# First spline block fed from unscaled copies, with idle matmuls ahead of the first w transform

### What does this kernel compute?

```python
def _L1_conv_ref(x, grid, W):
    bases = _spline_bases(x, grid, SPLINE_ORDER)      # 12 knots, cubic
    return jnp.einsum('...ck,ck->...c', bases, W)
def _gn(v, G=16, eps=1e-5):
    g = v.reshape(B_, H_, W_, G, C_ // G)
    m = jnp.mean(g, axis=(1, 2, 4), keepdims=True)
    s = jnp.var(g, axis=(1, 2, 4), keepdims=True)
    return ((g - m) / jnp.sqrt(s + eps)).reshape(v.shape)
...
    x = x + _L0_conv_ref(_gn(x), ...)
    x = x + _L1_conv_ref(_gn(x), L1_conv_grid, L1_conv_W)
    x = x + _L2_conv_ref(_gn(x), L2_conv_W, L2_conv_b)
    x = x + _L3_conv_ref(_gn(x), L3_conv_W)
```

### What was edited?

Nine matmuls of the cleared tile `SG` follow layer 0's last sums; nothing reads their result. `back0` of the second pair stands ahead of the first pair's `turn`, and writes to two other banks. The first 512 columns of the first pair are replicated as soon as they lie in `XT`, unscaled. For these the clamp's bounds are put in raw units (`ends_raw`, `clamp_raw`), and the square takes the scale and the offset (`square_raw`), each with one instruction for either image of the pair; these 512 columns of `XT` are scaled after the first clamp. Three of the second pair's four sums stand between these clamps, and its turn, statistics and scaling stand later in the first block.

```diff
+            pe.wait_ge(s_cross, HALVES)
+            pe.wait_ge(keep.s_cleared, 2)
+            for n in range(WARM):                      # WARM = 9
+                pe.matmul(P_m[0][:, 0:512], keep.SG[:, 0, 0:128], keep.SG[:, 0:4, 0:128], start=True, stop=True)
...
+        def before_scaling(eng):
+            k, before, use = bank_of("turn", 0, 0)
+            eng.wait_ge(free[k], before + 1)
...
             load_images(sp, 1, (0, 1))
+            before_scaling(sp)
+            copies(sp, 0, 0, ON_SP, 0, 512, first_in[0])
             load(2)
             sp.wait_ge(s_tn, 2)
-            for b in range(4):
-                copies(sp, 0, 0, 6 if b == 0 else ON_SP, b * 512, 512, first_in[b])
+            for b in range(1, 4):
+                copies(sp, 0, 0, ON_SP, b * 512, 512, first_in[b])
...
+            before_scaling(pool)
+            copies(pool, 0, ON_SP, 16, 0, 512, first_pool[0])
             channel_root(0)
+            pool.wait_ge(s_middle, 2)
+            pool.wait_ge(s_rs1, 1)
+            pool.tensor_tensor(moved[:], middle[:], rstd1[:], ALU.mult).then_inc(s_offset, 1)
+            pool.wait_ge(s_offset, 1)
+            pool.tensor_tensor(offset[:], shut[:].unsqueeze(1).broadcast_to([128, PAIR, KG]),
+                               moved[:].unsqueeze(2).broadcast_to([128, PAIR, KG]), ALU.subtract).then_inc(s_offset, 1)
...
+            def square_raw(n):
+                act.wait_ge(s_w, n + 1)
+                act.wait_ge(s_offset, 2)
+                for d2 in range(PAIR):
+                    to, src = [t[n].rearrange("q (f d) -> q d f", d=PAIR)[:, d2] for t in (QK, WK)]
+                    ins = act.activation(to, src, ACT.Square, bias=offset[:, d2, n:n + 1], scale=rstd1[:, d2:d2 + 1])
+                ins.then_inc(s_q, 1)
...
             rows_back(1)
-            act.wait_ge(s_tn, 2)
-            copies(act, 0, 6, 11, 0, 512, first_in[0])
-            turned(1, (0, 1, 2, 3))
             for i in range(OP):
                 for n in range(TILES):
-                    square(i, n)
+                    if first(i) and n < KG:
+                        square_raw(n)
+                    else:
+                        square(i, n)
+                    if first(i) and n == KG - 1:
+                        turned(1, (0, 1, 2, 3))
...
+            def scale(i, lo, hi, sem):
+                xi = XT[i % 3][:, lo:hi].rearrange("q (w h d) -> q d w h", h=H, d=PAIR)
+                for d2 in range(PAIR):
+                    dve.tensor_scalar(xi[:, d2], xi[:, d2], middle[:, d2:d2 + 1], rstd1[:, d2:d2 + 1],
+                                      ALU.subtract, ALU.mult).then_inc(sem, 1)
+            def ends_raw():
+                each = [128, PAIR, 2, KG]
+                of = [t[:].unsqueeze(2).unsqueeze(3).broadcast_to(each) for t in (dev1, middle)]
+                dve.tensor_tensor(wide[:], keep.ends[:].unsqueeze(1).broadcast_to(each), of[0], ALU.mult).then_inc(s_raw, 1)
+                dve.wait_ge(s_raw, 1)
+                dve.tensor_tensor(bounds[:], wide[:], of[1], ALU.add).then_inc(s_raw, 1)
+            def clamp_raw(n):
+                if n == 0:
+                    copied(dve, 0, 0)
+                    dve.wait_ge(s_raw, 2)
+                for d2 in range(PAIR):
+                    to = WK[n].rearrange("q (w f d) -> q d w f", w=4, d=PAIR)[:, d2]
+                    ins = dve.tensor_scalar(to, TT[:, :, 0:512].rearrange("q w (f d) -> q d w f", d=PAIR)[:, d2],
+                                            bounds[:, d2, 0, n:n + 1], bounds[:, d2, 1, n:n + 1], ALU.max, ALU.min)
+                ins.then_inc(s_w, 1)
...
             variance1(0)
+            add_x1(1, (0,))
             scale_in(0)
-            add_x1(1, (0, 1, 2, 3))
-            for n in range(3):
-                clamp(0, n)
+            for n in range(KG):
+                clamp_raw(n)
+                if n == 0:
+                    scale(0, 0, 512, s_raw)
+                add_x1(1, (n + 1,))
+            clamp(0, 3)
+            clamp(0, 4)
+            add_spline(0, 0)
+            clamp(0, 5)
+            normalise(1)
+            clamp(0, 6)
+            deviations(1)
+            clamp(0, 7)
+            clamp(0, 8)
+            add_spline(0, 1)
+            variance1(1)
+            clamp(0, 9)
+            scale_in(1)
...
             back0(0)
             back0_w(0, (0, 1, 2, 3))
+            back0(1)
             turn(0, (0, 1, 2, 3))
-            back0(1)
+            back0_w(1, (0,))
             mean1_tensor(0)
             variance1_tensor(0)
-            back0_w(1, (0, 1, 2, 3))
-            turn(1, (0, 1, 2, 3))
-            back0(2)
+            back0_w(1, (1, 2, 3))
             for i in range(OP):
                 for n in range(TILES):
                     add_up(i, n)
+                    if first(i) and n == 1:
+                        turn(1, (0, 1, 2, 3))
+                    if first(i) and n == 2:
+                        back0(2)
...
-                    if n == 1 and not last(i):
+                    if n == (5 if first(i) else 1) and not last(i):
                         mean1_tensor(i + 1)
...
-                    if n == 2 and not last(i):
+                    if n == (6 if first(i) else 2) and not last(i):
                         variance1_tensor(i + 1)
```

More of the change, by code:

```diff
@@ L635, in phase_depth @@
         LATE = 4 * LAST
+        WARM = 9
         PARTS0 = [(kg, d2) for kg in range(4) for d2 in range(PAIR)]
@@ L891, in __init__ @@
         self.gk = pl.sb("gk", [128, KNOTS])
-        self.low, self.high, self.shut = [pl.sb(name, [128, KG]) for name in ("low", "high", "shut")]
+        self.ends, self.shut = pl.sb("ends", [128, 2, KG]), pl.sb("shut", [128, KG])
+        self.low, self.high = self.ends[:, 0], self.ends[:, 1]
         self.dc = pl.sb("dc", [128, 128])
@@ L1046, in spline_weights @@
                                                  self.far[rows, g:g + 1], ALU.mult, ALU.mult))
-        self.link(dve, dve.tensor_scalar(self.low[:], self.rel[:], 0.0, None, ALU.min))
-        self.link(dve, dve.tensor_scalar(self.high[:], self.rel[:], 0.0, None, ALU.max))
+        self.link(dve, dve.tensor_scalar(self.low, self.rel[:], 0.0, None, ALU.min))
+        self.link(dve, dve.tensor_scalar(self.high, self.rel[:], 0.0, None, ALU.max))
         self.link(dve, dve.tensor_scalar(self.shut[:], self.rel[:], -1.0, None, ALU.mult))
@@ L1090, in phase_images @@
         UB = pl.sb("ub", [128, PAIR, 256])
+        wide, bounds = [pl.sb(name, [128, PAIR, 2, KG]) for name in ("wide", "bounds")]
+        moved, offset = pl.sb("moved", [128, PAIR]), pl.sb("offset", [128, PAIR, KG])
         rstd1 = pl.sb("rs_ch", [128, PAIR])
@@ L1103, in phase_images @@
         s_x1 = pl.sem("x1")
-        s_bn1, s_ms1, s_vr1, s_pm1, s_mean1 = pl.sem("bn1s"), pl.sem("ms1s"), pl.sem("vr1s"), pl.sem("pm1s"), pl.sem("mean1s")
-        s_dv1, s_dd1, s_sv1, s_pv1 = pl.sem("dv1s"), pl.sem("dd1s"), pl.sem("sv1s"), pl.sem("pv1s")
+        s_bn1, s_ms1, s_vr1, s_pm1, s_less1 = pl.sem("bn1s"), pl.sem("ms1s"), pl.sem("vr1s"), pl.sem("pm1s"), pl.sem("less1s")
+        s_sv1, s_pv1 = pl.sem("sv1s"), pl.sem("pv1s")
         s_ve1, s_rs1, s_tn = pl.sem("ve1s"), pl.sem("rs1s"), pl.sem("tns")
-        s_dev1, s_middle, s_lines = pl.sem("dev1s"), pl.sem("middles"), pl.sem("lines")
+        s_raw, s_offset, s_back1, s_kept1 = pl.sem("raws"), pl.sem("offsets"), pl.sem("back1"), pl.sem("kept1")
+        s_middle, s_lines = pl.sem("middles"), pl.sem("lines")
         first_in, first_pool = [[pl.sem(f"{name}{b}") for b in range(4)] for name in ("first_in", "first_pool")]
@@ L1156, in phase_images @@
         assert OP == 4
-        TAKEN = [("back0", 0, 2), ("turn", 0, 4), ("back0", 1, 2), ("turn", 1, 4)]
+        TAKEN = [("back0", 0, 2), ("turn", 0, 4), ("turn", 1, 4)]
         for i in range(OP):
@@ L1217, in copied @@
             if i == 0:
-                eng.wait_ge(first_in[b], 16 * (11 if b == 0 else ON_SP))
-                eng.wait_ge(first_pool[b], 16 * (5 if b == 0 else 16 - ON_SP))
+                eng.wait_ge(first_in[b], 16 * ON_SP)
+                eng.wait_ge(first_pool[b], 16 * (16 - ON_SP))
             elif b % 2 == 0:
@@ L1370, in channel_root @@
                     pool.wait_ge(s_tn, 2 * i)
+                if i == 1:
+                    squared(pool, 0, KG - 1)
                 pool.tensor_tensor(rstd1[:], ve1[:], st.mhalf[:, 0, 0:PAIR], ALU.pow).then_inc(s_rs1, 1)
@@ L1389, in clear @@
                 pool.memset(four[:, u], 0.0).then_inc(s_clear, 1)
+            before_scaling(pool)
+            copies(pool, 0, ON_SP, 16, 0, 512, first_pool[0])
             channel_root(0)
+            pool.wait_ge(s_middle, 2)
[4 more added lines that the diff above has]
+                               moved[:].unsqueeze(2).broadcast_to([128, PAIR, KG]), ALU.subtract).then_inc(s_offset, 1)
             pool.wait_ge(s_tn, 2)
-            for b in range(4):
-                copies(pool, 0, 11 if b == 0 else ON_SP, 16, b * 512, 512, first_pool[b])
```

(60 more changed lines are left out.)

### What did one profiled run look like?

One profiled execution on the slowest core, in us unless ns is written; L12 is line 12 of the kernel. 1 busy time (PEld: TensorE's weight loads), 2 busy tenths in 40 slices (PEclk: granted clock), 3 DMA queues, 4 the chain that ended last, 5 costly groups with the idle time before them and its releaser, 6 DMA issues.

```text
span 837.6 us, 20601 instructions; the slowest of 8 cores (825.6 to 837.6 us)
## 1 busy us (share of the span) xinstructions
PE 641.4 (77%) x8743; PEld 426.3 (51%) x8743; DVE 533.0 (64%) x1078; ACT 281.9 (34%) x467; POOL 285.4 (34%) x318
## 2 busy tenths in 40 slices
PE   9998998897665665756667656567799988989677
PEld 5787877764342443433434323254245343557666
DVE  4987978599444586465566485437988697734214
ACT  3555555431100111101111101014868485823111
POOL 6898895699996000000000000006313224100000
PEclk9999999899678878868887668768999999999768
DMA  8999999299999999999999999637573435434453
GB/s 276 323 342 334 334 340 327 82 288 326 311 321 348 336 345 345 343 340 330 343 347 346 329 345 340 210 82 216 147 164 102 126 89 140 146 115 103 103 167 138
DMA packets 46998, 211.27 MB, mean 252 GB/s; under 512 B 16488, under 2 KB 27080, under 8 KB 33468
## 3 DMA queue, kind: packets, MB, share of 16 engines
q1 hardware_dynamic: 39750, 199.96, 73.7%
q0 software_dynamic: 2528, 6.25, 2.7%
q10 hardware_dynamic: 4630, 3.76, 1.5%
HBM read 183.22 MB, written 9.44 MB: 230 GB/s over the span
## 4 chain that ended last, share of the span: by engine, by line
DMA 34%; PE 25%; DVE 9%; issue 7%; SPq 2%; POOL 2%; ACT 1%; ACTq 0%; DVEq 0%; POOLq 0%
DMA O_four<-in_L_conv_w 19%; DMA L_w<-in_L_conv_w 13%; PE B_pm L842 6%; PE C_pu L1834 3%; PE C_pf L1841 3%; SPq L716 2%; PE L_pd L236 2%; DVE C_wk L1598 1%; POOL C_copies L1227 1%; PE C_pb L1798 1%; PE C_pa L1743 1%; PE C_pa L1783 1%; PE C_pa L1902 1%; PE C_pa L1864 1%; DVE O_four L1598 1%
## 5 line engine op out<-in xcount | busy, mean ns | idle before, releaser
L774 DVE TENSOR_TENSOR B_cross<-B_pm,L_diag 128x1024 f32<-128x1024 f32 x63 | 77.2, 1225 | 127.0 <-PE B_pm L842 125.5
L665 POOL DMA_DIRECT2D K_im<-K_y_last x2 | 1.4, 680 | 279.2 <-ACT K_y_last L742 279.2
L842 PE MATMUL B_pm<-L_w,B_sz 128*32 128x256 f32 x608 | 54.7, 520 | 43.7 <-DMA L_w<-in_L_conv_w 43.7
L842 PE MATMUL B_pm<-L_w,L_shared 128*32 128x256 f32 x608 | 52.5, 506 | 36.9 <-DMA L_w<-in_L_conv_w 34.4
L779 DVE TENSOR_REDUCE B_r<-B_cross 128x128 f32<-128x1024 f32 x63 | 76.9, 1220 | 2.2
L545 PE MATMUL A_ph<-A_fh,L_once 128*64 128x68 f32 x1664 | 65.1, 228 | 6.3 <-issue 4.4
L545 PEld LDWEIGHTS A_ph<-A_fh,L_once 128*64 128x64 f32 x1664 | 59.8, 140 | 15.5 <-issue 6.2
L1449 ACT ACTIVATE C_square<-C_wk,K_shut 128x2048 f32<-128x2048 f32 x32 | 63.1, 1994 | 7.3 <-DVE C_wk L1598 7.3
L236 PEld LDWEIGHTS L_pd<-L_fd,L_modes 64*128 64x128 f32 x512 | 57.7, 308 | 12.0 <-issue 11.3
L742 ACT ACTIVATE B_sz<-L_pd 32x256 f32<-32x256 f32 x64 | 23.9, 374 | 117.7 <-PE L_pd L236 116.3
L236 PE MATMUL L_pd<-L_fd,L_modes 64*128 64x128 f32 x512 | 61.3, 395 | 0.5 <-DVE L_modes L329 0.5
(11 more groups left out here) (217 smaller groups left out, 1261.0 us busy)
## 6 DMA issues: line engine op xcount, KB each, us to landing
L_w<-in_L_conv_w SPq DMA_DIRECT2D x34, 2048.0 KB, 27.8
O_four<-in_L_conv_w SPq DMA_DIRECT2D x22, 2048.0 KB, 27.6
L_once<-in_x SPq DMA_DIRECT2D x12, 1024.0 KB, 18.9
O_four<-in_x SPq DMA_DIRECT2D x10, 1024.0 KB, 18.6
L_w<-in_x SPq DMA_DIRECT2D x10, 1024.0 KB, 18.8
L_w<-in_L_conv_w SPq DMA_DIRECT2D x12, 512.0 KB, 19.6
C_copies<-C_xt SPq DMA_DIRECT2D x40, 128.0 KB, 4.1
O_four<-in_L_conv_w SPq DMA_DIRECT2D x8, 512.0 KB, 15.1
```

Source lines behind the costliest of these rows:

```text
L774: dve.tensor_tensor(cross[:], P_m[half][:, :].rearrange("p (n b) -> p n b", b=8), l0.diag[:].unsqueeze(1).broadcast_to([128, 128, 8]), ALU ...
L842: ins = pe.matmul(P_m[half][kg * 32:kg * 32 + 32, at:at + 256], SZ[kw % 2][:, 2 * half + k2, hh * 4 + kg, 2 * s:2 * s + 2] .rearrange("p r ...
```

### How long did it take before?

| | before |
|---|---|
| median of 3 runs | 841.53 us |
| profiled execution | 839.63 us |
| its span on the slowest core | 837.6 us |
| TensorE matmuls busy | 641.4 us (77%) |
| VectorE busy | 533.0 us (64%) |
| ScalarE busy | 281.9 us (34%) |
| GpSimd busy | 285.4 us (34%) |

### What was predicted before the run?

Layer 0's weights set the pace to about 544 us, then the first pair's chain, then nearly dense VectorE. A first clamp 6.2 us earlier, less 4.2 us of VectorE work, left 2.0 us: 839.5 us, range 835.8 to 844.3.

### Did it help?

New time over old: 1.0147, so slower.

| | before | changed |
|---|---|---|
| median of the runs | 842.03 us | 854.83 us |
| ratio | | 1.0147 (95%: 1.0113 to 1.018) |
| profiled execution | 839.63 us | 854.74 us |
| its span on the slowest core | 837.6 us (core 1) | 852.6 us (core 4) |
| TensorE matmuls / VectorE busy | 641.4 / 533.0 us | 658.1 / 533.9 us |

In some executions the cores of one die show a lower granted clock and the time is longer; the ratios leave these executions out and the medians do not, and the trace of the last experiment is of such an execution, so its positions are read from the cores of the other die, 4 to 7.

What follows compares the result with a forecast made beforehand.

Steps and rivals of the forecast that it cites:

- Idle matmuls bring the clock up, and the first w transform gets 2.4 us shorter: First pair's w transform on TensorE: from 6.64 us to about 4 us at full clock, sums ending some 2.4 us earlier.
- The second pair's h transform in front of the first turn delays that turn by 1.2 us: TensorE before the first turn: waiting for images and 2.2 us of back0 put its start near 561.1, not 559.91.
- The first pair's statistics, no longer behind the second pair's h transform, take 0.7 us less: After the first turn: statistics no longer queue behind back0, which regains some 0.7 us.
- Raw copies let the first clamp start 6.2 us earlier: First pair: copies issued during the statistics land near 571.5, so the first clamp begins near 571.3 instead of 577.54.
- VectorE takes 4.2 us of more work behind that point, and about as much idle time goes as comes back: Behind the first clamp: sums 3.1, scaling 0.5, split clamps 0.6 us; about 1.2 us of idle time goes and returns.
- Strongest way to the other side: the second pair's scaling comes about 6 us late, its copies take 10 us, and the kernel ends at 844.5 us: First block: scaling near 601 us, not 594.71; second block 3 us late; slower by over 0.2% had chance 0.26.

Runs made afterwards that it cites:

- the last experiment: Changed kernel with the 1 MB load behind the first pair's copies and the second pair's sums, turn, statistics and scaling placed as before the change: 839.52 us, 1.0029.

### Why was the prediction wrong?

The forecast was 839.5 us, 2 us faster, in a range of 835.8 to 844.3 us. Measured were 854.83 us against 842.03, a ratio of 1.0147. All positions below are in us from the start of layer 0's last product, medians over the cores.

**The main cause is the place given to the second pair's preparation in the first spline block.** Its turn moved behind the second addition and its scaling behind the tenth clamp. The scaling starts at 64.2 instead of 51.6, 12.6 us later, and nothing catches up: from there to the third pair's scaling it takes 36.4 us, 36.6 before, so the third pair is some 12 us late and the kernel about as much. Putting only the late statistics and scaling into the old kernel made it 1.0109 times as long (1.0062 to 1.0157), some 9 us of its 838.36. Putting the whole second pair back in the changed kernel, with the third pair's 1 MB load out of the way, brought it from 1.0147 to 1.0029 (1.0003 to 1.0054).

**The second cause is the third pair's loads in front of the copies.** The change issues the first quarter's raw copies ahead of these loads, so the 1 MB load leaves SyncE at 572.71 us, 1.8 us ahead of the second quarter's copies; before, it left 6.7 us ahead of any copy, at 563.53 us. The copies' median landing goes from 2.5 to 4.4 us on SyncE's queue and from 2.8 to 6.2 us on GpSimd's, and the fourth clamp waits 7.37 us on the slowest core. With the loads put behind the second quarter's copies the wait went to the seventh clamp (6.30 us); with the 1 MB load behind all of the first pair's copies no clamp of the first block waited longer than 1.57 us for copies, and the copies landed in 2.4 us on both queues (medians, slowest core). This cause is worth about 5 us once the statistics stand earlier (1.0109 with them earlier, 1.0047 with the loads moved too), and little while they stand late: with the 1 MB load behind all copies but the late order kept, the ratio was 1.0161 (1.01 to 1.0221). The gains do not add: moving the loads alone brought the ratio from 1.0147 to 1.0133, the statistics alone to 1.0109, both to 1.0047.

Step by step:

- *Idle matmuls bring the clock up, and the first w transform gets 2.4 us shorter.* Wrong in size. It took 6.6 us (median over cores, 5.74 to 6.67) and takes 6.0 (3.69 to 6.68). On the slowest core nine idle matmuls took 3.33 us, and the granted clock was 0.56 through them, 0.50 through the h transform that followed and 0.54 through the w transform. The Trainium skill, TensorE: Matmul & The Clock Gate, section What's actually happening, says that the gate is set by how busy the engine has been recently; the trace agrees in that the clock came to full only behind the dense w transform (1.00 from 561.5 us). It cost nothing in the forecast, which had written this gain off. What the forecast did not have is the clock further on: behind 3.40 us of idle time TensorE made the first two additions of the block at the lower level (0.52 from 580 to 585 us), with 1.94 us for eight matmuls that took 1.06 us before, and the second pair's turn stands behind them.
- *The second pair's h transform in front of the first turn delays that turn by 1.2 us.* Right, and a little more. Its images arrive late, and the turn starts at 17.9 instead of 16.3, 1.6 us later.
- *The first pair's statistics, no longer behind the second pair's h transform, take 0.7 us less.* Wrong. From the turn to the variance it takes 7.1 us, 7.2 before (medians), and on three cores, the slowest among them, about 1 us more.
- *Raw copies let the first clamp start 6.2 us earlier.* Right: 28.9 instead of 34.4, 5.5 us.
- *VectorE takes 4.2 us of more work behind that point, and about as much idle time goes as comes back.* This step failed. The work was about right: three sums 3.3 us, the first block's scaling 0.73, the split clamps 0.6. But it was the work up to an unnamed point, while what the next block waits for is the second pair's scaling, and in front of that the change also puts two more clamps (2.6 us) and one more piece of the spline (1.7 us). And the waits were not level: on the slowest core 7.37 us for copies, 1.79 for the mean (1.11 before), 1.61 for the variance, 0.60 for the root. Together that is 19 us, against the 18.7 us by which the way from first clamp to scaling grew between the slowest cores (from 17.17 to 35.85 us). The loads in front of the second quarter's copies and their 7.37 us were not in the sum at all.
- *Strongest way to the other side: the second pair's scaling comes about 6 us late, its copies take 10 us, and the kernel ends at 844.5 us.* The mechanism was right and is what happened. It was mis-sized by a factor of two: the scaling came 12.6 us later, and the last of the copies landed 14.6 us behind it on the slowest core (612.36 to 626.95 us). Its issue came at 619.32 us, and 7.60 us of landing followed; what held it up was not tried. I also gave the second block only half of the delay, where it took all.

The Trainium skill, DMA: Bandwidth & Descriptors, section Queues, rings and completion order, says that descriptors of one queue's ring are consumed in ring order on each DMA engine. The trace agrees for SyncE's queue: what stood behind the 1 MB load (11.8 us to landing) was late, and the wait moved with the load's place. It is not the whole: the copies that GpSimd issued on a queue of their own landed late too (6.2 us against 2.8), and the order within SyncE's queue does not account for them.

What stays open is the 0.29% that is left with the second pair restored. On its core 4 the split steps, the first block's own scaling and a longer wait for the mean are some 4 us together, as much as the first clamp gained there (3.9 us); the wait for the mean grew because TensorE's first additions, which stand in front of it, came only 0.5 us earlier. That explains why nothing is gained, but not why 0.29% is lost; the raw steps, the early h transform and the idle matmuls were not taken out one by one. How much of the whole loss comes from the lower clock of the first additions was not tried either.

### What carries over to other kernels?

In a pipeline whose engines take instructions in a fixed order, find the instruction that the next block waits for, here the next pair's scaling, and sum work and waits up to it, on every engine in its chain: an earlier start of this block is worth nothing if that instruction moves later. A prefetch issued in a quiet stretch may be free; issue something small in front of it, and it can land in the way of transfers that are waited for, so its new time of issue belongs in the sum. Where two delays lie ahead of the same instruction, undoing one shows little: try each alone in the old kernel, and both together in the new.

### What did the runs show of the hardware that was not expected?

Two instructions of 128x1024, each over every second column, cost more than one of 128x2048, and not the same on each engine. VectorE's clamp took 1.34 us whole and 1.53 us as two; ScalarE's square took 2.00 us whole and 2.57 us as two. Three such steps add 0.6 us to VectorE and 1.7 us to ScalarE. The square's halves also take a scale, which the whole one does not, so the runs do not tell the price of the split from that of the scale.

The idle matmuls did not keep the clock for the w transform even where they ran at full clock themselves. With the whole second pair restored, the nine of them took 2.10 us on core 4 at a granted clock of 1.00, right behind layer 0. The w transform began 6.2 us behind their end, after 2.2 us of h transform and two waits of 4.0 us together; its granted clock was 0.57, and it took 6.46 us. More idle matmuls, or later ones, were not tried.

The clock was also low inside the block. On five cores of the changed kernel the first eight matmuls of the block's first addition took 1.93 or 1.94 us, behind 2.8 to 4.4 us in which TensorE was idle; on the other three they took 1.06 or 1.07 us, behind 2.4, 2.4 and 3.6 us. So the idle time just ahead does not tell by itself at which level they run.
